# A 16-expert layer summed over half of the tokens at a time, with a half's attention between the other half's sums

**Trace summary.** One profiled execution on the slowest core, in us unless ns is written; L12 is line 12 of the kernel. 1 busy time (PEld: TensorE's weight loads), 2 busy tenths in 40 slices (PEclk: granted clock), 3 DMA queues, 4 the chain that ended last, 5 costly groups with the idle time before them and its releaser, 6 DMA issues.

```text
span 550.5 us, 8031 instructions
## 1 busy us (share of the span) xinstructions
PE 500.2 (91%) x2816; PEld 323.3 (59%) x2816; DVE 322.0 (58%) x806; ACT 190.3 (35%) x368; POOL 84.0 (15%) x193
## 2 busy tenths in 40 slices
PE   6998999999998978997788889978888999989997
PEld 3765666667665636334553545558544555558996
DVE  2734546776675645995667542246576777265542
ACT  3533524443552534443432300030033444523332
POOL 1663000000001310000202190000122222020000
PEclk9999999999999999998998999999998999999999
DMA  8660000000000092000000074593153000002340
GB/s 209 110 174 4 0 1 1 0 1 1 1 1 1 0 273 67 1 1 0 1 0 1 1 259 97 86 150 143 30 64 115 1 0 0 2 2 88 123 132 23
DMA packets 32675, 29.81 MB, mean 54 GB/s; under 512 B 10539, under 2 KB 22579, under 8 KB 32643
## 3 DMA queue, kind: packets, MB, share of 16 engines
q1 hardware_dynamic: 32643, 29.38, 21.7%
HBM read 24.56 MB, written 0.29 MB: 45 GB/s over the span
## 4 chain that ended last, share of the span: by engine, by line
PE 69%; DVE 12%; DMA 5%; POOL 4%; SPq 4%; ACT 3%; issue 2%; DVEq 0%; POOLq 0%; ACTq 0%
PE PS L1485 9%; PE PS L352 9%; PE PS L326 7%; PE PS L1804 5%; PE PS L901 4%; PE PS L340 4%; PE PS L2231 3%; PE PS L1794 3%; PE PS L1779 3%; DMA weight_room<-comb_dram 2%; DMA room<-in_L_ffn_W 2%; PE PS L168 2%; DVE max L1910 2%; PE PS L1329 1%; POOL room L846 1%
## 5 line engine op out<-in xcount | busy, mean ns | idle before, releaser
L321 ACT ACTIVATE room<-PS 128x512 f32<-128x512 f32 (+7 forms) x119 | 56.9, 498 | 138.6 <-PE PS L1485 43.9
L412 DVE TENSOR_REDUCE row_max<-PS 128x1 f32<-128x1024 f32 x32 | 39.2, 1225 | 38.9 <-PE PS L326 38.9
L1485 PE MATMUL PS<-weight_room,room 128*128 128x384 f32 (+1 forms) x256 | 57.7, 385 | 3.6 <-DVE room L1529 3.5
L326 PE MATMUL PS<-ctxT,room 96*128 96x512 f32 x128 | 60.4, 594 | 0.0
L352 PE MATMUL PS<-room,ctx_rows 128*96 128x256 f32 x256 | 57.9, 379 | 0.8 <-ACT room L321 0.8
L471 ACT ACTIVATE room<-PS,neg_max 128x1024 f32<-128x1024 f32 x32 | 35.7, 1114 | 55.8 <-DVE neg_max L414 55.8
L1485 PEld LDWEIGHTS PS<-weight_room,room 128*128 128x128 f32 x256 | 39.1, 190 | 21.8 <-DVE room L1529 4.9
L352 PEld LDWEIGHTS PS<-room,ctx_rows 128*96 128x96 f32 x256 | 41.2, 163 | 16.4 <-issue 3.5
L1910 DVE TENSOR_REDUCE max<-PS 128x1 f32<-128x512 f32 x64 | 41.0, 685 | 5.8 <-PE PS L1779 5.2
L168 PE MATMUL PS<-pick,identb 128*128 128x512 bf16 x159 | 43.5, 400 | 0.0
L1989 ACT ACTIVATE room<-PS 128x1024 f32<-128x1024 f32 x32 | 31.0, 1021 | 32.4 <-PE PS L1794 32.3
(11 more groups left out here) (397 smaller groups left out, 768.6 us busy)
## 6 DMA issues: line engine op xcount, KB each, us to landing
weight_room<-in_L_ffn_W SPq DMA_DIRECT2D x24, 256.0 KB, 3.4
room<-comb_dram SPq DMA_DIRECT2D x14, 256.0 KB, 5.6
weight_room<-comb_dram SPq DMA_DIRECT2D x12, 256.0 KB, 11.3
room<-room SPq DMA_DIRECT2D x9, 256.0 KB
room<-weight_room SPq DMA_DIRECT2D x9, 96.0 KB
room<-comb5T SPq DMA_DIRECT2D x1, 768.0 KB
weight_room<-in_L_xattn_Wout SPq DMA_DIRECT2D x1, 512.0 KB, 8.9
weight_room<-in_L_ffn_We SPq DMA_DIRECT2D x1, 512.0 KB
```

The source lines that it names most:

```text
L321: return nc.scalar.activation(dst, src, ACT.Copy)
L326: ins = nc.tensor.matmul(bank(2 * (t % 2) + half), T_head[:, t * P:(t + 1) * P], ctxT[:, half * 512:(half + 1) * 512], start=True, stop=True)
L412: link(nc.vector.tensor_reduce(row_max[:, t:t + 1], PS[:, 2 * (t % 2):2 * (t % 2) + 2, :], mybir.AxisListType.XY, ALU.max))
L1485: ins = nc.tensor.matmul(bank(t)[:, 0:width], scaled[:, e % 2, t * P:(t + 1) * P], w[:, e, :], start=(e == 0), stop=(e == E5 - 1))
```

**Timings so far.**

| Kernel before | |
| --- | --- |
| median of 3 runs | 559.82 us (553.4 to 561.73) |
| profiled execution, its own time | 552.24 us |
| its span in the trace | 550.5 us |
| busy in the span: TensorE matmul | 500.2 us (91%) |
| VectorE | 322.0 us (58%) |
| ScalarE | 190.3 us (35%) |
| GpSimd | 84.0 us (15%) |
| mean granted TensorE clock | 0.991 |
| chain of waits, shares: TensorE, VectorE, DMA, GpSimd, DMA queue | 69%, 12%, 5%, 4%, 4% |

**Task.**

```python
def bitnet_linear(x, W, b):                     # W ternary, x in 8-bit integers
    w_scale = max(mean(abs(W)), 1e-5)
    qW = sign(W) * (abs(W) > 0.5 * w_scale)
    i_scale = max(max(abs(x)), 1e-8) / 127.0    # over the whole tensor
    qx = clip(round(x / i_scale), -128, 127)
    return einsum('...i,oi->...o', qx, qW) * (w_scale * i_scale) + b

def layer4(text, ctx):                          # quantised attention
    image = bitnet_linear(bitnet_linear(ctx, W_d2v, b_d2v), W_img, b_img)
    fused = bitnet_linear(text, W_txt, b_txt)
    for Wa, ba in ((W_att0, b_att0), (W_att1, b_att1)):
        kv = bitnet_linear(image, Wa, ba)
        k = concatenate([kv, kv], -1)
        attn = softmax(einsum('bse,bpe->bsp', fused, k) / sqrt(E))
        fused = fused + 0.1 * einsum('bsp,bpe->bse', attn, k)
    avg = mean(image, axis=1, keepdims=True)
    h = relu(bitnet_linear(concatenate([fused, avg]), W_f1, b_f1))
    return bitnet_linear(h, W_f2, b_f2)

def layer5(x):                                  # 16 experts, w from a router
    w = softmax(masked)                         # tokens x 16
    moe = lambda p: einsum('ne,neh->nh', w, einsum('nc,ech->neh', x, p))
    q, k, v = moe(q_proj), moe(k_proj), moe(v_proj)
    attn = softmax(einsum('bth,bsh->bts', q, k) / sqrt(h))     # b = 2, t = s = 256
    o = einsum('bts,bsh->bth', attn, v)
    return einsum('enh,ehc->nc', einsum('ne,nh->enh', w, o), o_proj)

x = x + layer4(layernorm(x), ctx); x = x + layer5(layernorm(x)); x = x + layer6(layernorm(x), ctx)
```

**Patch.** In layer 5 the sums run in steps of one product on VectorE and four on TensorE. After four experts with all tokens, a step of phase 0 takes two experts and one half of the tokens (256, one batch); phase 1 takes all its steps so. The attention of a half is cut into five pieces, which stand between steps: those of half 0 in phase 0, those of half 1 in phase 1. All spread router rows stay in SBUF, in five groups of transfers, and a third one is made by TensorE for phase 0. The layernorm of layer 6 and its query product are split into halves, the first of them inside the last steps of phase 1. In layer 4 the maxima, reciprocals, turns and copies of the attention take another order, the scale of the scores moves into the keys, the negation into the maximum, integers take two operations, and the maximum of the hidden layer is taken from PSUM before the bias and the activation. Layers 2 and 3 use the same attention maximum, read router scores from PSUM and add the output bias after the experts; some counts of matmuls on constants change. The core of the diff, with common indentation removed (the helpers whose definitions are not shown carry the bodies of the code before, cut to a half):

```diff
...
+LN_SPLIT = (6,)
+def ln_pieces(n):
+    return ((0, 1), (2, 3)) if n in LN_SPLIT else ((0, 1, 2, 3),)
...
-def att_max_dve(dve, link, n, t, keys, scale):
+def att_max_dve(dve, n, t, keys):
     dve.wait_ge(att_scores, T * n + t + 1)
-    link(nc.vector.tensor_reduce(row_max[:, t:t + 1], bank(t)[:, 0:keys], X, ALU.max))
-    nc.vector.tensor_scalar(neg_max[:, t:t + 1], row_max[:, t:t + 1], -scale, None, ALU.mult).then_inc(att_negmax, 1)
+    nc.vector.tensor_reduce(neg_max[:, t:t + 1], bank(t)[:, 0:keys], X, ALU.max, negate=True).then_inc(att_negmax, 1)
...
+def att_exp_act(act, n, keys, tiles=range(T)):
+    for t in tiles:
         act.wait_ge(att_negmax, T * n + t + 1)
-        nc.scalar.activation(att[:, t, 0:keys], bank(t)[:, 0:keys], ACT.Exp, bias=neg_max[:, t:t + 1], scale=scale,
+        nc.scalar.activation(att[:, t, 0:keys], bank(t)[:, 0:keys], ACT.Exp, bias=neg_max[:, t:t + 1],
                              accum_out=row_sum[:, t:t + 1]).then_inc(att_exp, 1)
...
-    link(nc.vector.tensor_copy(logits[:, :, 0:E3], bank(6)[:, 0:T * E3].rearrange("p (t e) -> p t e", t=T)))
-    top_dve(link, logits, E3)
-    shift_dve(link, logits, E3)
-    top2_dve(link, logits, E3)
+    scores = bank(6)[:, 0:T * E3].rearrange("p (t e) -> p t e", t=T)
+    top_dve(link, scores, E3)
+    shift_dve(link, scores, E3)
...
-    link(nc.vector.tensor_reduce(total[:], comb[:, :, 0:E3], X, ALU.add))
-    for t in range(T):
-        ins = nc.vector.scalar_tensor_tensor(out=x[:, t, :], in0=bo3[:], scalar=total[:, t:t + 1], in1=x[:, t, :],
-                                             op0=ALU.mult, op1=ALU.add)
-    link(ins)
...
+    link(nc.vector.tensor_reduce(total[:], comb[:, :, 0:E3], X, ALU.add))
+    for t in range(T):
+        ins = nc.vector.scalar_tensor_tensor(out=x[:, t, :], in0=bo3[:], scalar=total[:, t:t + 1], in1=x[:, t, :],
+                                             op0=ALU.mult, op1=ALU.add)
+    link(ins)
...
+        nc.vector.tensor_scalar(key_scale[:, 0:1], both[:, 2:3], S4, None, ALU.mult)
+        nc.vector.tensor_scalar(key_scale[:, 1:2], both[:, 6:7], S4, None, ALU.mult).then_inc(l4_both, 1)
...
     link(nc.vector.tensor_scalar(w, src, i_inv[0:rows, n:n + 1], ROUND, ALU.mult, ALU.add))
-    link(nc.vector.tensor_scalar(w, w, ROUND + 127.0, ROUND - 128.0, ALU.min, ALU.max))
-    nc.vector.tensor_scalar(q, w, ROUND, None, ALU.subtract).then_inc(l4_ints, 1)
+    nc.vector.tensor_scalar(q, w, ROUND, 127.0, ALU.subtract, ALU.min).then_inc(l4_ints, 1)
...
+def l4_shares_dve(dve, link, n, t):
+    dve.wait_ge(att_exp, T * n + t + 1)
+    link(nc.vector.reciprocal(row_inv[:, t:t + 1], row_sum[:, t:t + 1]))
+    nc.vector.tensor_scalar(att[:, t, :], att[:, t, :], row_inv[:, t:t + 1], 0.1, ALU.mult, ALU.mult).then_inc(att_ready, 1)
...
-        for t in range(T):
-            att_max_dve(dve, link, n, t, KB, S4)
-        for t in range(T):
-            dve.wait_ge(att_exp, T * n + t + 1)
-            link(nc.vector.reciprocal(row_inv[:, t:t + 1], row_sum[:, t:t + 1]))
-            nc.vector.tensor_scalar(att[:, t, :], att[:, t, :], row_inv[:, t:t + 1], 0.1, ALU.mult, ALU.mult).then_inc(att_ready, 1)
-        for t in (1, 3):
-            att_copy(dve, nc.vector.tensor_copy, n, t, KB)
+        for t in (0, 1):
+            att_max_dve(dve, n, t, KB)
+        l4_shares_dve(dve, link, n, 0)
+        for t in (2, 3):
+            att_max_dve(dve, n, t, KB)
+        for t in (1, 2, 3):
+            l4_shares_dve(dve, link, n, t)
+        att_copy(dve, nc.vector.tensor_copy, n, 3, KB)
         dve.wait_ge(att_out, T * (n + 1))
         nc.vector.tensor_tensor(cat[:, 0:N], cat[:, 0:N], bank(6), ALU.add).then_inc(l4_fused, 1)
     dve.wait_ge(l4_fused, 2)
...
-        dve.wait_ge(l4_feat, 8 + c)
-        ins = nc.vector.tensor_reduce(chunk_max[:, c:c + 1], hid4[:, c, :], X, ALU.max, apply_absolute_value=True)
-    link(ins)
-    abs_max_dve(5, chunk_max[:])
+        dve.wait_ge(l4_ps, 10 + c)
+        ins = nc.vector.tensor_reduce(chunk_max[:, c:c + 1], bank(c), X, ALU.max).then_inc(l4_chunk_max, 1)
+    dve.wait_ge(l4_chunk_max, 4)
+    dve.wait_ge(l4_both, 6)
+    link(nc.vector.scalar_tensor_tensor(out=chunk_max[:], in0=chunk_max[:], scalar=both[:, 4:5], in1=bf14[:],
+                                        op0=ALU.mult, op1=ALU.add))
+    nc.vector.tensor_reduce(part_max[:, 5:6], chunk_max[:], X, ALU.max).then_inc(l4_part_max, 1)
     whole_max_dve(dve, 5)
...
-        for t in range(T):
-            att_turn_pe(pe, n, t, KB, att_ready, T * l)
-            if t >= 1:
-                l4_attended_pe(pe, n, l, t - 1)
-        l4_attended_pe(pe, n, l, T - 1)
+        att_turn_pe(pe, n, 0, KB, att_ready, T * l)
+        l4_attended_pe(pe, n, l, 0)
+        att_turn_pe(pe, n, 1, KB, att_ready, T * l)
+        att_turn_pe(pe, n, 2, KB, att_ready, T * l)
+        l4_attended_pe(pe, n, l, 1)
+        att_turn_pe(pe, n, 3, KB, att_ready, T * l)
+        for t in (2, 3):
+            l4_attended_pe(pe, n, l, t)
...
-        att_exp_act(act, l + 1, KB, S4)
-        for t in (0, 2):
+        att_exp_act(act, l + 1, KB, (0, 1))
+        att_copy(act, act_copy, l + 1, 0, KB)
+        att_exp_act(act, l + 1, KB, (2, 3))
+        for t in (1, 2):
             att_copy(act, act_copy, l + 1, t, KB)
...
-        act.wait_ge(l4_ps, 10 + c)
+        act.wait_ge(l4_chunk_max, c + 1)
...
+L5_PAIRS = ((0, 1), (2, 3), (4, 5), (6, 7), (8, 9), (13, 14), (10, 11), (12, 15))
+L5_STEPS = (tuple(((e, 0), (e, 1)) for e in range(4)) + tuple(((a, half), (b, half)) for half in range(2) for a, b in L5_PAIRS[2:]),
+            tuple(((a, half), (b, half)) for half in range(2) for a, b in L5_PAIRS))
+L5_HALF = (10, 8)
+L5_GROUPS = ((3,), (4, 5), (6, 7, 8, 9), (13, 14, 10, 11), (12, 15, 2, 0, 1))
...
+    l5_weight_pe(pe, 1)
+    l5_weight_pe(pe, 2)
+L5_WEIGHT_BANK = (4, 5, 7)
...
+def l5_step_pe(pe, phase, n):
     width, w = ((3 * D, proj5), (D, oproj5))[phase]
...
+    pe.wait_ge(l5_scaled[phase], n + 1)
+    for k in range(2):
+        e, half = L5_STEPS[phase][n][k]
+        for q in range(2):
+            ins = nc.tensor.matmul(bank(2 * half + q)[:, 0:width], scaled[:, n % 2, k * K5 + q * P:k * K5 + (q + 1) * P], w[:, e, :],
                                    start=(e == 0), stop=(e == E5 - 1))
...
+    for group in range(5):
+        for e in L5_GROUPS[group]:
+            sp.dma_start(l5_wide(e), row(comb_dram[e], P)).then_inc(l5_wide_loaded[group], 16)
+def l5_step_dve(dve, phase, n, source):
+    if n >= 2:
+        dve.wait_ge(l5_used[phase], n - 1)
+    elif phase == 1:
+        dve.wait_ge(l5_used[0], E5 - 1 + n)
+    (e, half), (f, other) = L5_STEPS[phase][n]
+    for group in range(5):
+        if (e in L5_GROUPS[group] or f in L5_GROUPS[group]) and (phase == 1 or e >= 3):
+            dve.wait_ge(l5_wide_loaded[group], 16 * (len(L5_GROUPS[group]) + (group == 3)))
+    if e == f:
+        if e < 3:
+            dve.wait_ge(l5_weight, e + 1)
+        weight = bank(L5_WEIGHT_BANK[e]) if e < 3 else l5_wide(e)
+        nc.vector.tensor_tensor(scaled[:, n % 2, :], source[:], weight, ALU.mult).then_inc(l5_scaled[phase], 1)
+        return
+    rows = source[:, half * K5:(half + 1) * K5].unsqueeze(1).broadcast_to([P, 2, K5])
+    nc.vector.tensor_tensor(scaled[:, n % 2, :].rearrange("p (a n) -> p a n", a=2), rows, l5_wide_pair(e, half),
...
+def l5_qk_pe(pe, half):
+    pe.wait_ge(l5_qkv, 2 * half + 2)
+    if half == 0:
+        pe.wait_ge(l5_scaled[0], 3)
+    for k in range(2):
+        for q in range(2):
+            ins = nc.tensor.transpose(bank(4 + k)[:, q * P:(q + 1) * P], qkv5[:, 2 * half + q, k * D:(k + 1) * D], ident[:])
+        ins.then_inc(l5_qk_turned, 1)
+def l5_att_scores_pe(pe, half):
+    pe.wait_ge(l5_qk, 2 * half + 2)
+    for t in (2 * half, 2 * half + 1):
+        nc.tensor.matmul(bank(t)[:, 0:K5], queryT[:, t * P:(t + 1) * P], key5T[:, half * K5:(half + 1) * K5],
+                         start=True, stop=True).then_inc(att_scores, 1)
+def l5_att_turn_pe(pe, half):
+    for q in range(2):
+        pe.wait_ge(att_exp, 3 * T + 2 * half + q + 1)
+        for k in range(K5 // P):
+            ins = nc.tensor.transpose(bank(4 + q)[:, k * P:(k + 1) * P], shares5[:, q, k * P:(k + 1) * P], ident[:])
+        ins.then_inc(att_turned, 1)
+def l5_att_out_pe(pe, half):
+    for q in range(2):
+        t = 2 * half + q
+        pe.wait_ge(att_copied[q], 2 * 3 + half + 1)
+        for k in range(2):
+            ins = nc.tensor.matmul(bank(6)[:, t * P:(t + 1) * P], shares5T[:, q, k, :], qkv5[:, 2 * half + k, 2 * D:3 * D],
+                                   start=(k == 0), stop=(k == 1))
+        ins.then_inc(att_out, 1)
+def l5_o_pe(pe, half):
+    pe.wait_ge(l5_o, 2 * half + 2)
+    for t in (2 * half, 2 * half + 1):
+        ins = nc.tensor.transpose(bank(7)[:, t * P:(t + 1) * P], o5[:, t, :], ident[:])
+    ins.then_inc(l5_o_turned, 1)
...
```

(185 more changed lines are left out.)

198 lines of the change are left out of this document (81 added, 117 removed).

**Forecast.** TensorE was taken to bound the 16-expert layer. Gains of 7 to 8 us there, 6 us in the quantised attention and 1 us in the middle layers made 14 to 15 us: from 559.82 us to 545 us, range 535 to 554 us.

**Effect.** Change in run time: -3.3%.

| | before | after |
| --- | --- | --- |
| median | 558.24 us (553.4 to 561.73, 4 runs) | 536.2 us (535.25 to 541.13, 4 runs) |
| profiled execution, its span | 552.24, 550.5 us | 535.25, 533.4 us |
| granted clock of that execution | 0.991 | 0.994 |

The ratio is 0.9673, with a 95% interval of 0.961 to 0.9736: faster by 18 us by the ratio, by 22 us between the medians, by 17.1 us between the two traces. Executions more than 1.5% above the fastest of their kernel are left out of ratios; with layers 2 to 4 changed alone that leaves one of four, so that run has no ratio.

A forecast was written before the change was run, and what follows sets the result against it.

The forecast's parts named there:

- The products stay, the idle time between them goes: 16-expert layer: TensorE's products stay the same in number and width, idle time between them goes, 7 us won, about 2 lost.
- the feared wait on VectorE: 16-expert layer: in-order VectorE puts small operations between products, about 2 us lost; at worst 24 us, about 570 us, chance 0.04.
- The reload of the router rows: 16-expert layer: reload of twelve router rows, 12.54 us on the chain, overlapping 4.6 us of attention idle time, removed.
- Layernorm and query in halves: After the 16-expert layer: half of the following layernorm and query runs inside the last steps, another 2 to 3 us.
- Layer 4, 6 us: Quantised attention: earlier maxima, one integer pass fewer and fewer small operations, counted as 6 us.
- Reciprocals and turns after two maxima of the softmax: Quantised attention: starting these after two row maxima, not four, should save 1.5 to 2 us in each of two passes.
- The integers: Quantised attention: one of three integer passes goes, 0.88 us for one chunk, about 2 us on the chain.
- Layers 2 and 3, 1 us: The two middle layers: together they give 1 us.
- The sum of 14 to 15 us: Whole kernel: total gain from the 16-expert layer (7 to 8 us), quantised attention (6 us) and two middle layers (1 us).

**Why the prediction was right, and where its sum was not.**

The main cause of the 22 us between the medians is that TensorE, which bounds the 16-expert layer, no longer stands still there: in the two traces, both at full clock in this stretch, its idle time in the layer's sums fell from 6.8 to 1.0 us and the sums from 75.22 to 67.59 us. Layers 2 to 4 give about 7 us more in these traces, through shorter chains and, in layer 4, a stretch at half clock that is gone. Each part undone by itself in the new kernel (536.2 us) gives: the attention back in one piece between the sums 543.7 us (7.5 us lost), the third router row back in DRAM 539.85 us (3.65 us), layers 2 to 4 as before 544.55 us (8.35 us), the layernorm of layer 6 whole again 536.25 us (nothing). The four make 19.5 us. By the lowest execution of each they lose 6.5, 4.4, 6.9 and -0.2 us, together 17.6, against 17.5 us between the lowest executions of the two kernels (552.7 and 535.25 us). The runs were taken in three sets, in which the kernel before had medians of 558.24, 556.96 and 554.33 us; the kernel after was measured in the first set alone, and the intervals of the ratios overlap. So the traces carry the split of layer 5, where the first costs 8.24 us and the second 3.1 us between the same two points.

- "The products stay, the idle time between them goes", 7 us less 2 for VectorE's turns: right in kind. The sums gained 7.6 us where 5 were counted, since the feared wait on VectorE came to 0.8 us, in two places.
- The reload of the router rows was named beside the idle time of the attention, not as a price of its own, and that was right: with rows kept and the attention in one piece the gap between the phases was still 12.5 us, against 12.9. A link of 12.54 us on the chain was worth under 0.5 us, because the attention beside it was as long.
- Layernorm and query in halves, 2 to 3 us: this term was wrong. The stretch behind the sums did shrink by 2.8 us, but with both whole again (and five more matmuls on constants behind the sums) the kernel took the same 536.25 us. The half inside holds the last steps up by 1.5 us, and the rest was lost in layer 6.
- Layer 4, 6 us: the trace gives 5.7, but by other terms, so the match is luck in part. Reciprocals and turns after two maxima of the softmax were to save 1.5 to 2 us in each of two passes. The first turn did come that much sooner: 5.3 us behind the start of the score products in the kernel before, 3.7 us in the kernel after, in both passes. But the passes became only 0.66 and 0.83 us shorter: what failed is that the rest would run on as before. In the new order tile 0's products stand ahead of tile 1's turn in TensorE's program, and TensorE waits twice for ScalarE's copy of a turned tile, 0.69 and 0.23 us, where the turn of tile 1 filled this wait before. The timeline of the second pass, before and then after (start, us, engine, line, and in brackets the idle time and what ended it; L752 and L772 are turns, L1329 and L1372 the products behind them):

```profile
279.94 1.25 PE L752 MATMUL PS<-ident,room 128*128 128x128 f32 x8 [1.56 <-DVE room L1250]
281.29 1.16 PE L1329 MATMUL PS<-room 128*128 128x128 f32 x8
```

```profile
274.17 0.60 PE L772 MATMUL PS<-ident,room 128*128 128x128 f32 x4
275.45 1.16 PE L1372 MATMUL PS<-room 128*128 128x128 f32 x8 [0.69 <-ACT room L340]
276.45 1.05 PE L772 MATMUL PS<-ident,room 128*128 128x128 f32 x8
277.74 1.16 PE L1372 MATMUL PS<-room 128*128 128x128 f32 x8 [0.23 <-ACT room L340]
```

  The Trainium skill says on its page "TensorE: Matmul & The Clock Gate", in Part 2, that matmuls stay in program order. The trace agrees: tile 1's shares were ready at 275.81 us, and its turn came when tile 0's products ended, at 276.61 us by the chain. No run changes this order alone. The integers gave 1.8 us of the 2 foretold, the hidden layer's maximum from PSUM 0.8 us. Six matmuls on constants at the layer's start, which before ran 2.43 us at a clock that fell to 0.50, took 1.30 us at full clock; nothing in the sum had that.
- Layers 2 and 3, 1 us: 1.6 us.
- The clock is the missing term, and most of why 545 us was too high. The sum of 14 to 15 us was read from one execution of the kernel before, of 552.24 us, and taken off the median of 559.82 us. Between the two traced executions the gain is 17 us, so the sum itself was 2 to 3 us short. The other 6 to 7 us are that the kernel before's median lay 7.6 us above its traced execution, and the kernel after's median only 0.95 us above its own. The mean clock goes with this: 0.991 in the execution of 552.24 us, 0.982 in one of 556.96 us. As an estimate, (1 - 0.991) x 550.5 us is 5.0 us and (1 - 0.982) x 555.2 us is 10.0 us (clocks and spans of the two), and the difference is near the 4.7 us between their times. The result lies inside the stated range by 1.2 us only, and that is luck.
- That the change also removes places where the clock can fall is shown for two of them, in one trace each: the attention in one piece was followed by a clock of 0.50 and cost 1.7 us that way, the wait for the third row 1.7 us. That these places make the median of the kernel before so much higher is argued and not shown. The new order of layer 5 took 67.59 us in each of the three traces that had it unaltered; the same old layers 2 to 4 took 117.15 us in one trace and 122.91 us in another.

The Trainium skill puts it thus on that page, in Part 1: "the default state is throttled, and activity releases the throttle." The traces here agree as far as they go: the clock falls to 0.50 behind idle stretches and comes back while TensorE works. But it did not fall behind each of them: the start of layer 6, with the same work on TensorE, was followed by half clock in the kernel after and by full clock with the layernorm whole and with layers 2 to 4 as before.

What stays open: why the clock fell at some of these places in one execution and not in the next, and what the half-clock stretch in layer 6 would cost if it were gone for good; filling gaps moved it and the time did not settle it.

**What to carry to other kernels.**

Where one engine bounds a stage and a dependent chain of small steps stands between two of its long runs, cut the chain into pieces and set them between the steps of another half of the work: here 12.5 us of chain became 5.9 us of TensorE's time. Do not price a transfer by its link in the chain of waits: ask what else ended at the same time (12.54 us on the chain, under 0.5 us gained). And when work is brought forward on one engine, look up what filled the next engine's waits before: two maxima done early brought the first turn 1.6 us forward, and half of that was lost again, because the second tile's turn no longer stood in the wait for the first tile's copy.

**What the runs showed of the hardware.**

- The clock fell though no single gap was long. In the kernel after it fell at about 391.3 us behind windows with 0.89 and 1.19 us of TensorE work in 2 us; with the attention in one piece, behind 12.5 us that held 7.3 us of work, with no idle time of more than 1.5 us in a row. Nor did such a stretch always bring it down: with layers 2 to 4 as before, and with the layernorm whole, the same two windows of 0.89 and 1.19 us were followed by full clock (1.00), and in the kernel before so were 12.9 us of attention with 8.4 us of work.
- A product on VectorE of 128 x 512, 0.69 us by itself, took 2.64 us (by the chain of waits) beside a GpSimd operation on 128 x 1024. In the timeline of the kernel before (start, us, engine, line), the two start together, and the first of VectorE's two products ends only after GpSimd's:

```profile
321.12 2.12 POOL L1716 TENSOR_TENSOR room<-room 128x1024 f32<-128x1024 f32 x1 [0.18 <-POOL room L1712]
321.15 4.08 DVE L1529 TENSOR_TENSOR room<-xT,room 128x512 f32<-128x512 f32 x2 [3.83 <-DMA room<-comb_dram]
```

  The Trainium skill has this on its page "SBUF — State Buffer", in the section on the two separate sides: VectorE with two operands in SBUF and GpSimd share a pair of ports, and whoever starts first holds it for the whole instruction. The trace agrees: GpSimd began 0.03 us earlier and ended at 323.24 us, VectorE's product 0.55 us later, at 323.79 us. One such pair is in the trace, and no run set it apart.
- The store of the router rows, 32 KB, landed after 1.59 us in the trace before and 3.54 us with layers 2 to 4 alone. In the kernel after it took 2.8 us and nothing waited for it.
